# Work moved between engines in the stage from slots to attention

## The edit

- The block bounds are no longer loaded at one place before the attention. TensorE loads two in each of the last four groups of the q, k, v stage, between the turn and the projection; ScalarE and VectorE load one in each group of the GLU stage behind the attention. TensorE's wait for the end of the stage becomes waits for the reads of its three banks, and the memset of bank 6 goes ahead into the q, k, v stage.
- The experts' rows (XL, one multiply for each quarter) move from GpSimd to VectorE. The x1 scaling of the second half (groups 4 to 7) and the whole x2 scaling move from ScalarE (one instruction for each tile of 128 columns) to VectorE (one for each group of 512).
- On TensorE the scan's products of a group come ahead of the router's logits of that stretch, and scan, best_two, positions and gates stand in another order on VectorE.
- GpSimd scatters 34 row tiles ahead of the attention, not 40. The loads of the experts' first weights go out together behind the last load of heads, not in pairs beside the last four.

```diff
         STEPS = N // 2 + 5
-        EARLY_ROWS = 40
+        EARLY_ROWS = 34
         NFILL = (XTILES + FN - 1) // FN
         def chunk_at(j, lag):
...
             sp.wait_ge(x3T_ready, NG)
             for i in range(2, NT // 2):
                 load_pair(i)
-                if i >= NT // 2 - 4:
-                    if i == NT // 2 - 4:
-                        sp.wait_ge(xs_ready, 16 * NT * TOP)
-                    for e in range(2 * (i - NT // 2 + 4), 2 * (i - NT // 2 + 5)):
-                        sp.dma_start(MW1[:, e, :], moe_w1[:, e, :]).then_inc(ld_w1, 16)
+            sp.wait_ge(xs_ready, 16 * NT * TOP)
+            for e in range(E):
+                sp.dma_start(MW1[:, e, :], moe_w1[:, e, :]).then_inc(ld_w1, 16)
             meet(sp, 4)
             sp.dma_start(MW2, moe_w2).then_inc(ld_w2, 16)
...
                                             ALU.add).then_inc(xn_added, 1)
                 if n < NFILL:
                     fill(n)
-            for of, q in ROOTS[8:16]:
+            for of, q in ROOTS[8:17]:
                 root(of, q)
-            def expert_rows(q):
-                if q < 2:
-                    pool.wait_ge(xn_quarter, 4 + q + 1)
-                else:
-                    pool.wait_ge(xn_late, q - 1)
-                nc.gpsimd.tensor_tensor(XL[:, quarter(q), 0:C], XN[:, quarter(q), 0:C],
-                                        RS[:, quarter(q)].unsqueeze(2).broadcast_to([P, QT, C]), ALU.mult).then_inc(xl_ready, 1)
-            pool.wait_ge(x1_ready, NG)
-            pool.wait_ge(rstd_ready, root_no("x1n", 2))
-            expert_rows(0)
-            root("x1n", 3)
-            expert_rows(1)
-            expert_rows(2)
-            pool.wait_ge(rstd_ready, root_no("x1n", 3))
-            expert_rows(3)
             root("x2", 0)
+            root("x2", 1)
             pool.wait_ge(ft_out, 16 * NFILL)
             pool.wait_ge(pos_ready, 1)
...
                 pool.indirect_dma_start(xs_dram, bass.IndirectOffsetOnAxis(ap=PJI[:, n // TOP, n % TOP:n % TOP + 1], axis=0),
                                         XL[:, n // TOP, :], None).then_inc(xs_ready, 16)
-            for q in range(1, 4):
-                for n in range(6 * (q - 1), 6 * q):
+            for q in range(2, 4):
+                for n in range(8 * (q - 2), 8 * (q - 1)):
                     sort_row(n)
                 root("x2", q)
-            for n in range(18, EARLY_ROWS):
+            for n in range(16, EARLY_ROWS):
                 sort_row(n)
             meet(pool, 3)
...
             mm(bank[0][:, NT * E:NT * E + E], co["rln_b"].broadcast_to([P, P]), m2["router"], start=True, stop=True)
             def x1_turn(g):
-                pe.wait_ge(xr_ready, g + 1)
+                if g < NG // 2:
+                    pe.wait_ge(xr_ready, g + 1)
+                else:
+                    pe.wait_ge(xr_late, g - NG // 2 + 1)
                 if g >= 1:
                     pe.wait_ge(xrT_copied, g)
                 transposes(bank[7], XR[:, g * TG:(g + 1) * TG, :]).then_inc(xrT_ready, 1)
...
                               start=True, stop=True)
                 last.then_inc(qkv_ready, 1)
+            ends = [0]
+            def load_ends():
+                pe.wait_ge(ends_ready, 1)
+                for e in (len(ends) - 1, len(ends)):
+                    ends.append(pe.value_load(BII[0:1, e:e + 1], min_val=e + 1, max_val=NBLK))
             pe.wait_ge(x1_ready, NG)
             x1_turn(0)
             x1_turn(1)
+            scan_inputs(0)
             route(0)
             route(1)
-            scan_inputs(0)
             x1_turn(2)
             x1_turn(3)
+            scan_inputs(1)
+            scan_turn(0)
             route(2)
             route(3)
-            scan_inputs(1)
-            scan_turn(0)
             x1_turn(4)
             x1_turn(5)
+            scan_inputs(2)
+            scan_turn(1)
             route(4)
             route(5)
-            scan_inputs(2)
-            scan_turn(1)
             x1_turn(6)
             x1_turn(7)
+            scan_inputs(3)
+            scan_turn(2)
             route(6)
             route(7)
-            scan_inputs(3)
-            scan_turn(2)
-            row_counts()
+            scan_inputs(4)
             scan_turn(3)
             x2_turn(0)
-            scan_inputs(4)
+            row_counts()
+            scan_turn(4)
+            scan_inputs(5)
             project(0)
             x2_turn(1)
-            scan_turn(4)
-            scan_inputs(5)
+            scan_turn(5)
+            scan_inputs(6)
             project(1)
             x2_turn(2)
-            scan_turn(5)
-            scan_inputs(6)
+            scan_turn(6)
+            scan_inputs(7)
             project(2)
             x2_turn(3)
-            scan_turn(6)
-            scan_inputs(7)
+            scan_turn(7)
             project(3)
-            x2_turn(4)
-            scan_turn(7)
-            project(4)
-            x2_turn(5)
-            project(5)
-            x2_turn(6)
-            project(6)
-            x2_turn(7)
-            project(7)
-            meet(pe, 3)
-            ends = [0] + [pe.value_load(BII[0:1, e:e + 1], min_val=e + 1, max_val=NBLK) for e in range(E)]
+            for g in range(4, NG):
+                x2_turn(g)
+                load_ends()
+                project(g)
+            pe.wait_ge(q_rest, NG)
+            pe.wait_ge(k_rest, NG)
+            pe.wait_ge(v_copied, NG)
             def scores(i):
                 c, hq = i // NQ, i % NQ
...
             def scale_x1(q):
                 act.wait_ge(rs2_ready, q + 1)
-                if q < 2:
-                    act.wait_ge(xn_quarter, 4 + q + 1)
-                else:
-                    act.wait_ge(xn_late, q - 1)
+                act.wait_ge(xn_quarter, 4 + q + 1)
                 for t in range(q * QT, (q + 1) * QT):
                     last = A(XR[:, t, :], XN[:, t, 0:C], ACT.Identity, bias=zero_col, scale=RS2[:, t:t + 1])
                     if t % TG == TG - 1:
...
                 act.wait_ge(decay_ready, g + 1)
                 A(ta_t[r], ta_t[r], ACT.Identity, bias=cst[:, 13:14], scale=0.499).then_inc(decay_used, 1)
-            def scale_x2(g):
-                if g * TG % QT == 0:
-                    act.wait_ge(rstd_ready, root_no("x2", g * TG // QT))
-                for t in range(g * TG, (g + 1) * TG):
-                    last = A(XR[:, t, :], XN[:, t, 0:C], ACT.Identity, bias=zero_col, scale=RS[:, t:t + 1])
-                last.then_inc(x3_ready, 1)
             def turned_x2(g):
                 act.wait_ge(x3T_ready, g + 1)
                 if g >= 2:
...
             turned_x1(0)
             turned_x1(1)
             scale_x1(1)
+            scan_gates(0)
             turned_x1(2)
             turned_x1(3)
-            scan_gates(0)
-            scale_x1(2)
             scan_gates(1)
             turned_x1(4)
             turned_x1(5)
-            scale_x1(3)
             scan_gates(2)
             turned_x1(6)
             turned_x1(7)
             scan_gates(3)
-            scale_x2(0)
-            scale_x2(1)
             turned_x2(0)
-            act.wait_ge(gap_ready, 1)
-            A(G12[:, 1, :], G12[:, 1, :], ACT.Exp).then_inc(gap_exp, 1)
             scan_gates(4)
             high_parts(0)
             turned_x2(1)
+            act.wait_ge(gap_ready, 1)
+            A(G12[:, 1, :], G12[:, 1, :], ACT.Exp).then_inc(gap_exp, 1)
             middle_parts(0)
-            scale_x2(2)
             scan_gates(5)
             high_parts(1)
-            scale_x2(3)
             turned_x2(2)
             middle_parts(1)
             scan_gates(6)
...
             turned_x2(3)
             middle_parts(2)
             scan_gates(7)
-            scale_x2(4)
             high_parts(3)
-            turned_x2(4)
-            middle_parts(3)
-            scale_x2(5)
-            high_parts(4)
-            turned_x2(5)
-            middle_parts(4)
-            scale_x2(6)
-            high_parts(5)
-            turned_x2(6)
-            middle_parts(5)
-            scale_x2(7)
-            high_parts(6)
-            turned_x2(7)
-            middle_parts(6)
-            high_parts(7)
-            middle_parts(7)
-            ends = [0] + [act.value_load(BII[0:1, e:e + 1], min_val=e + 1, max_val=NBLK) for e in range(E)]
+            for g in range(4, NG):
+                turned_x2(g)
+                middle_parts(g - 1)
+                high_parts(g)
+            middle_parts(NG - 1)
             def sums_copied(c):
                 act.wait_ge(pv_ready, NQ * (c + 1))
...
                     ff_turned(0)
                     scale_x3(1)
+            ends = [0]
+            act.wait_ge(ends_ready, 1)
             for g in range(1, NG + 1):
                 if g + 1 < NG:
                     scale_x3(g + 1)
...
                         if n >= 2:
                             act.wait_ge(gu_used, n - 1)
```

(64 more changed lines are left out.)

## What the kernel has to compute

```python
x = layernorm(x_after_block_one)          # eps 1e-5
# branch A
h = rmsnorm(x, w_mix)
a = 0.001 + 0.998 * sigmoid(h @ Wd.T + bd)
u = sigmoid(h @ Wg.T + bg) * tanh(h @ Wv.T + bv)
x2 = x + scan(a, u)                       # s[t] = a[t] * s[t-1] + u[t]
q, k, v = split(rmsnorm(x2, w_attn) @ Wqkv.T)
x3 = x2 + sliding_attention(q, k, v, window=128, heads=16) @ Wo.T
A = x3 + glu_ffn(rmsnorm(x3, w_ffn))      # hidden size 512
# branch B: 8 experts, 2 for each token
logits = (ln(x) * s + b) @ router.T + rb  # eps 1e-6
gates = top-2 of softmax(logits), renormalized
Bout = sum over the two experts of gate * expert(ln_e(x))
out = x_after_block_one + A + Bout
```

## Where the time went without the edit

| what | value |
|---|---|
| median of 3 runs | 795.38 us (793.3 to 796.46) |
| the profiled execution: its own time / span | 796.43 us / 794.6 us |
| mean granted TensorE clock | 0.895 |
| busy: TensorE / VectorE / ScalarE / GpSimd | 631.4 / 542.6 / 464.6 / 421.0 us |
| the chain that ended last, shares of the span: TensorE / ScalarE / VectorE / issue | 27% / 15% / 13% / 8% |
| costliest group: attention's exponentials on ScalarE | 148.6 us |

### Its profile

One profiled execution on the slowest core, in us unless ns is written; L12 is line 12 of the kernel. 1 busy time (PEld: TensorE's weight loads), 2 busy tenths in 40 slices (PEclk: granted clock), 3 DMA queues, 4 the chain that ended last, 5 costly groups with the idle time before them and its releaser, 6 DMA issues.

```text
span 794.6 us, 16707 instructions
## 1 busy us (share of the span) xinstructions
PE 631.4 (79%) x5346; PEld 451.7 (57%) x5346; DVE 542.6 (68%) x1507; ACT 464.6 (58%) x1184; POOL 421.0 (53%) x385
## 2 busy tenths in 40 slices
PE   0588866878596388989877888898999999999950
PEld 0344454755353255656555665654566699999950
DVE  6989973764976478998898889856555444434328
ACT  2533303366487489978977898974342365565530
POOL 4875100490277789988987777755000055555430
PEclk9888976577788779998999999999999999999985
DMA  8053200000034985554445860002000022222239
GB/s 284 24 119 81 54 28 0 0 1 0 11 113 144 214 190 92 93 78 59 68 76 87 111 98 2 2 2 106 1 0 1 21 70 70 73 69 69 73 90 271
DMA packets 77796, 58.53 MB, mean 74 GB/s; under 512 B 6688, under 2 KB 73760, under 8 KB 77472
## 3 DMA queue, kind: packets, MB, share of 16 engines
q1 hardware_dynamic: 73312, 48.69, 27.9%
q0 software_dynamic: 4416, 8.99, 4.0%
HBM read 34.82 MB, written 22.83 MB: 73 GB/s over the span
## 4 chain that ended last, share of the span: by engine, by line
PE 27%; ACT 15%; DVE 13%; issue 8%; DMA 4%; POOL 1%; DVEq 1%; SPq 0%; POOLq 0%; ACTq 0%
ACT SM L1210 8%; PE PS L979 5%; PE PS L987 5%; DVE PS L1747 4%; DMA y_by_choice<-BIG,DSTI 3%; PE PS L958 3%; DVE NM L1751 3%; PE PS L919 3%; PE PS L920 3%; ACT SM L1221 2%; PE PS L895 2%; DVE ACC L1849 2%; ACT BIG L1203 2%; DVE RC L1760 1%; PE PS L966 1%
## 5 line engine op out<-in xcount | busy, mean ns | idle before, releaser
L1210 ACT ACTIVATE SM<-PS,NM 128x128 f32<-128x128 f32 x512 | 148.6, 387 | 42.4 <-DVE NM L1751 42.3
L598 POOL DMA_INDIRECT y_by_choice<-BIG,DSTI x72 | 69.3, 962 | 149.0 <-DVE BIG L1843 137.1
L579 POOL TENSOR_TENSOR SM<-SM,M 128x512 f32<-128x512 f32 x77 | 97.8, 1275 | 24.2 <-ACT SM L1221 23.3
L468 POOL TENSOR_TENSOR RS<-VE,MH 128x8 f32<-128x8 f32 (+1 forms) x25 | 41.4, 1660 | 108.2 <-DVE VE L1318 71.7
L1280 ACT ACTIVATE BIG<-PS,CO 128x256 f32<-128x256 f32 x144 | 63.7, 474 | 54.0 <-PE PS L979 54.0
L1751 DVE TENSOR_REDUCE NM<-PS 128x4 f32<-128x512 f32 x128 | 88.1, 689 | 3.4
L1747 DVE COPY_PREDICATED PS<-M,PS 128x512 f32<-128x512 uint32 x120 | 82.5, 687 | 5.2 <-PE PS L857 3.2
L547 POOL DMA_INDIRECT x_sorted<-BIG,PJI x64 | 67.5, 1055 | 29.6 <-issue 28.7
L1221 ACT COPY SM<-PS 128x512 f32<-128x512 f32 x128 | 80.1, 627 | 0.4 <-PE PS L867 0.2
L579 POOL TENSOR_TENSOR R<-SM,M 128x512 f32<-128x512 f32 x51 | 65.6, 1292 | 15.3 <-ACT SM L1221 14.9
L867 PE MATMUL PS<-M,SM 128*128 128x128 f32 x512 | 73.0, 288 | 0.0
(11 more groups left out here) (291 smaller groups left out, 1317.9 us busy)
## 6 DMA issues: line engine op xcount, KB each, us to landing
x_sorted<-SM SPq DMA_DIRECT2D x7, 715.0 KB, 6.0
BIG<-x_sorted SPq DMA_DIRECT2D x37, 130.0 KB, 2.2
BIG<-y_by_choice SPq DMA_DIRECT2D x16, 256.0 KB, 5.2
BIG<-k_parts SPq DMA_DIRECT2D x28, 144.0 KB
q_parts<-SM SPq DMA_DIRECT2D x8, 384.0 KB, 2.6
k_parts<-R SPq DMA_DIRECT2D x8, 384.0 KB, 3.2
BIG<-q_parts SPq DMA_DIRECT2D x32, 96.0 KB
BIG<-k_parts SPq DMA_DIRECT2D x32, 96.0 KB
```

The costliest lines, as they stand in the source:

```text
L579: nc.gpsimd.tensor_tensor(PC4[i % RT], PT4[i % RT], m2["maskcur"].unsqueeze(1).broadcast_to([P, HQ, P]), ALU.mult).then_inc(pc_ready, 1)
L598: pool.indirect_dma_start(y_dram, bass.IndirectOffsetOnAxis(ap=DSTI[:, t:t + 1], axis=0), YB[t], None).then_inc(y_sent[t], 16)
L1210: last = A(P4[i % R3][:, h, :], PSQ[i % 2][:, h, P:2 * P], ACT.Exp, bias=NM[:, i % 2, h:h + 1])
```

## Expected

The q, k, v stage was taken to go at the pace of groups handed between TensorE, ScalarE and VectorE, ScalarE and partly VectorE tightest. 6 - 1 + 1 + 9 = 15 us off 795.4 made 780 us, 8 times in 10 within 770 to 790.

## On the chip

New time over old: 1.0042, so close to no change.

The changed kernel takes 798.99 us (median of 14 runs, 794.47 to 800.7), the kernel before in the same sessions 794.47 us (14 runs, 792.93 to 798.21). The ratio is 1.0042, 95% interval 1.0026 to 1.0057: about 3.3 us slower, where 15 us less had been forecast. (The ratio goes by the mean of the runs; the two medians lie 4.5 us apart.) The profiled execution took 798.58 us, its span is 796.5 us and its mean granted TensorE clock 0.902.

The account below looks back on a forecast made before the run.

Parts of the forecast that it names:

- half of ScalarE's relief as time: 9 us, of which the last four groups give some 4 us: In the q, k, v stage, about 19 us of scalings leave ScalarE; half counted as gain, 9 us.
- The register loads: Between the last q, k, v subtraction and the attention's memset, moving eight loads of about 0.75 us each gains 6 us.
- two terms of 1 us for TensorE that cancel: On TensorE, its pairs of register loads may cost 1 us; no longer waiting for the last low parts gains 1 us.
- The rival of the prediction: VectorE paces the q, k, v stage, 13 us more; attention's earlier start lost: 802 us; slower by over 0.5%: chance 0.05.
- The attention and all behind it I expect unchanged: From the start of the attention to the kernel's end, no change in time was expected.

## Afterwards

### Why the prediction was wrong

- **The measured outcome.** The change makes the kernel 0.42% slower (0.26 to 0.57%) because of one part of it, TensorE's new order in the q, k, v stage. The projection of a group was put behind the turn of the next scan, while ScalarE's list kept that scan's gates directly ahead of its first step on that projection. So the gates feed the scan, the scan holds up the projection, the projection holds up ScalarE, and ScalarE the next gates: three engines take turns, 14.2 us a group, and ScalarE stands idle 7.80, 7.53 and 4.40 us for three projections. With three projections alone put back ahead of the scan turns the kernel took 790.7 us, against 799.0 us, and was 0.6% faster than the kernel before; with TensorE's new order of that stage alone put into the kernel before it took 819.0 us, 3% slower. The place of the three projections costs about 8 us, all the rest of the change gains about 5.

- **The step that failed: "half of ScalarE's relief as time: 9 us, of which the last four groups give some 4 us".** The change takes some 19 us of scalings from ScalarE, and the prediction counted half of that as gain. It took the order of the steps as given and priced only their durations, though the diff moved the projections against the scan. ScalarE was relieved, and filled the time with 31.6 us of waiting for projections: 11.9 of it until the rows' places were known, the other 19.7 in the loop. The stretch from the known row places to the end of the q, k, v stage (its last low part) grew from 56.4 to 65.5 us. With the three projections put back it took 56.3 us, as long as before the change. What the relief can give there stays open, since that run puts back only part of the order: two turns of x2 still stood behind the next scan turn and its products, and ScalarE waited 5.50 and 5.47 us for them. For the second of them TensorE had the time: it stood idle for 2.00 us just ahead of that scan turn (224.21 us), and the scaled rows had been there since 215.43 us. Beside this ScalarE waited 2.60 us for a turn whose rows VectorE scaled late, and its groups 4 to 6 waited 1.74, 1.25 and 0.78 us until the stores of k parts freed their buffers. The router's part ahead of the stage became 4.1 us shorter (46.3 to 42.2 us); no run tells the relief from the other new orders there, and in another profile the same code took 39.3 us.

- **The register loads: right in size, wrong in worth.** The prediction counted 6 us for eight register loads that stood between the end of the stage and the attention, and two terms of 1 us for TensorE that cancel. The gap of 6.2 us was there. But under it ran the loads of the first heads, the store of the last parts and GpSimd's scatter, with the DMA engines 86 to 87% busy from 255 to 295 us. With the loads alone moved, the first scores waited for the first heads, the attention began 3.4 us earlier, and the time did not change (793.9 us, ratio 0.9997, 0.9979 to 1.0016). As that wait shows, the loads of the first heads took 2.8 of the 6.2 us; where the other 3.4 went is not shown. In the changed kernel the stage ended 4.2 us later and the way from there to the first exponentials was 4.3 us shorter, so that both attentions began at 277.3 us. With the register loads moved and the first heads loaded ahead of a store of k parts, the wait only moved: that store took 8.64 us in place of 4.4, the attention began at 273.8 us as without the step, and the kernel took 797.2 us, so no time was gained. The Trainium skill (DMA: Bandwidth & Descriptors, Issuing engines are not separate DMA queues) says that transfers started by ScalarE, SyncE or GpSimd run on the same 16 DMA engines and interleave. No run here tests that rule, since the loads and the store that met were all started by SyncE.

- **The rival of the prediction came near the measured time, 802 against 799.0 us, by chance.** It said that VectorE would set the pace with its 13 us more, and that the earlier start of the attention would be lost to the scatter and to the loads of heads. The first did not come about: in 215 to 255 us VectorE is busy 24.0 of 40 us in the changed kernel, less than the 28.8 us of the kernel before, and the run with three projections put back keeps all of its added work and takes 790.7 us. Of the second the loads of heads are shown, and only in part: with the register loads alone moved they held the first scores from 268.2 to 272.0 us.

- **"The attention and all behind it I expect unchanged" held up to the expert loops.** From the first to the last exponentials it is 247.2 us before and 247.1 us after. From the first to the last scatter of the expert loops it is 132.8 us before and 134.7 after.

- **What could have been read.** ScalarE's and TensorE's lists in the diff, laid side by side for one group: on TensorE the scan turn of group g + 4 now precedes the projection of group g and the turn of x2 for group g + 1, on ScalarE the gates of g + 4 precede the high parts of g (its first step on that projection), as before. With VectorE's scan between gates and scan turn that closes a loop through three engines. The Trainium skill (Perfetto Trace Analysis, Optimization Strategy) says that the same gap repeating for a stretch of the kernel, on the engine that should be saturated, can mean too few buffers in SBUF or PSUM. Here the gaps of 7.80, 7.53 and 4.40 us ahead of the projections went away with no buffer added, by the order alone; gaps of 5.50, 5.47 and 2.60 us then stood ahead of the turns of x2, and what would remove those was not tried.

### What to carry to other kernels

When a diff reorders one engine's list, lay the lists of all engines for one group beside each other and follow who waits for whom: one step moved across a handoff can close a loop in which the engines take turns, and no sum of durations shows it. Idle time on the way to a phase can be worth less than its length, because of what runs under it; look which transfers and scatters end just behind the gap before counting it as gain. A wait of the same kind at each group, on an engine that was just relieved, was the mark of such a loop here. When putting an order back to test it, put back every step that moved, or say which stayed: here three projections were put back, and two turns were left.

### What the runs showed that was not expected

The expert loops, which the change does not touch, take 1.3 to 2.3 us longer in every kernel whose register loads stand elsewhere: from first to last scatter 134.7, 134.5, 134.7, 134.9 and 135.1 us in those five, 132.8 and 133.3 us in the two that load ahead of the attention, by one profile of each. In the changed kernel one scatter, issued at 688.5 us, takes 4.25 us. The DMA view of 688 to 693 us of the changed kernel (a queue: packets, MB, share; an issue: count, median us to landing):

```profile
q8 instruction: 1, 0.02, 1.2%
...
y_by_choice<-BIG,DSTI POOLq DMA_INDIRECT x3, 4.3
```

and of the kernel before:

```profile
y_by_choice<-BIG,DSTI POOLq DMA_INDIRECT x4, 2.2
```

In the changed kernel a packet of the instruction queue falls into this stretch; in the kernel before there is none. That the place of the register loads shifts when instructions are fetched, and that this holds up the scatter, is argued from these rows and not shown.

The granted clock of TensorE also differs between executions of the same code: in 165 to 180 us, where the changed kernel and the one with three projections put back have the same steps, it is 0.84 and 1.00 of the 2.4 GHz level, and the places of the rows are known 2.9 us sooner after the last row of XN in the latter (39.3 against 42.2 us). A shift of that size between two single profiles says nothing by itself.
